# One comparison per rank, three route banks, weights on 128 partitions, and a new order of all calls, in a two-layer fusion kernel on eight cores

## The chip, the cores and the metric

The kernel runs on the 8 cores of one Trainium2 chip. Each core works on two of 16 independent samples and no core talks to another. The metric is the device time of the slowest core in microseconds (us). Beside the time of a run there is one profiled execution, whose page and trace are those of its slowest core, core 4.

## The reference, cut to what matters

For each sample the input is a 96 x 96 image and 128 text tokens of width 64. Written short:

```
h = concat(haar_resize(image) @ W + b, text)        # 64 + 128 = 192 tokens of 64
h = h + attention(layernorm(h))                     # keys = values = queries
x = layernorm(h)
w = x @ wr + br                                     # one route weight per token
selected = the 95 tokens of the 192 with the largest w (ties: the earlier one)
h = h + x + where(selected, w * (gelu(x @ w1 + b1) @ w2 + b2), 0)
x = layernorm(h)
h = h + window_attention(rmsnorm(rope(x @ wq.T)), rmsnorm(rope(x @ wk.T)), x @ wv.T) @ wo.T   # 16 query heads, 1 key head
x = layernorm(h); e = argmax(x @ router + rb)       # one of 32 experts
h = h + relu(relu(x @ W1[e] + b1[e]) @ W2[e] + b2[e])
```

## The kernel before, in words

The 384 tokens of a core lie in three tiles of 128 (tiles 0 and 1 are 128 tokens of one sample each, tile 2 holds the last 64 of both). Every engine runs its own list of calls, written out by hand at the end of its block, and waits on semaphores; there is no planner. A call is a small function of the step, for instance `scores(n, u)`, and n counts tiles in the order `ORDER = (0, 2, 1)`.

- SyncE issues the eight input loads (`ld_pix`, `ld_first`, `ld_txt`, `ld_q` for the weights of the second attention, `ld_route`, `ld_rope`, `ld_mask`, `ld_w`), and later two small DMAs per tile that copy the transposed row maxima `mT` into rows 63 and 127 of `hot`.
- First stage: image to tokens, `first_normed`, `first_transposed` into `xaT`, `first_scores`, `first_exponentials`, `first_contexts`, `attended`. Among these TensorE also does `centred(i)`, which subtracts the mean over the input width from the raw weights `w_raw`; VectorE splits the result in `split_weights(i)` into `w_hi` and `w_lo`.
- Routing: `routes` writes the route weight of every token along the rows of PSUM banks 0 and 6. `own_routes` takes each token's own weight from the diagonal (`wcol`). `ranks` makes two passes over each tile: `is_equal` times the table `before`, then `is_gt` plus that result, summed into `rank`. `first_hidden`, `gelu`, `first_bias` and `first_outputs` compute the feed-forward; `processed` adds it to `h`.
- Second attention: `residual_transposed`, `residual_high` and `residual_low` give the transposed input as two float32r parts; `queries(n, k)` and `keys_values(n)` multiply it by the weights. Then `query_rope` and `key_rope` (VectorE), `rotate` (GpSimd), `squares` (ScalarE, the sums by ScalarE or by `query_squares`), `query_roots`, `inverse_roots`, `scale`, `queries_transposed`, `high` and `low`, `scores`, `row_max`, `maxima_transposed`, `maxima` (ScalarE), the DMA into `hot`, `exponents`, `probabilities`, `contexts`, `reciprocals`, `normalised`, `contexts_transposed`, `projected`.
- Last stage: router, expert picks as a one-hot product, hidden layer, outputs.

`warm_...(n)` are n matmuls on the constant tile `idle`; their results are not used. The word "DVE" in the rows is VectorE, "ACT" ScalarE, "POOL" GpSimd, "PE" TensorE, "SPq" the queue of SyncE.

## Time and profile before

| | us |
|---|---|
| three runs: lowest, median, highest | 91.16, 93.06, 95.32 |
| the profiled execution, device time | 91.1 |
| span of its slowest core (4) | 89.3 |
| spans of the other seven cores | 86.4 to 87.5 |
| busy on core 4: PE, DVE, ACT, POOL | 73.3, 53.1, 41.6, 19.7 |

The device time is 1.8 us more than the span of the slowest core. A busy TensorE is not one at its peak: 13.1 us of its 73.3 are the warm matmuls. The share of an engine is a mean over stages that have different limits.

### The profile page before, as it was taken

Reading aid. Unit: us, or ns where it says so; the run is one execution under the profiler, and the core shown is the slowest. Engines: PE = TensorE matmul, PEld = TensorE weight load, DVE = VectorE, ACT = ScalarE, POOL = GpSimd, SP = SyncE. Lnnn points to the kernel's source line nnn. Section 1 sums busy time; section 2 is a strip of 40 time slices with the busy share of each in tenths; the row PEclk is TensorE's granted clock in tenths of the full one; section 3 lists DMA queues with packets and bytes.
Section 4 is the critical chain, followed back from the end, with each engine's and each line's share of the span. In section 5 each row is a group of like instructions: output and inputs, shape, how many; then the busy total and the mean of one; then the engine's idle time right before and its main releaser. Section 6 shows DMA issues by size and latency. Waiting matters only on the chain.

```text
span 89.3 us, 2209 instructions; the slowest of 8 cores (86.4 to 89.3 us)
## 1 busy us (share of the span) xinstructions
PE 73.3 (82%) x863; PEld 56.0 (63%) x863; DVE 53.1 (59%) x169; ACT 41.6 (47%) x134; POOL 19.7 (22%) x33
## 2 busy tenths in 40 slices
PE   3999986998945009985999798789899997889990
PEld 2853772856634008764778577767689887576980
DVE  5139537587899998998885407573016219472631
ACT  6014971254879995723811343342840381515210
POOL 4000294200057305993940000020000000000000
PEclk9999999999999985899655559999999999999999
DMA  1889930000000000000000000000000000000001
GB/s 37 126 218 321 330 124 0 0 4 0 7 0 4 0 0 0 0 0 0 2 2 0 0 0 11 0 0 2 2 7 0 7 0 7 0 0 4 0 7 44
DMA packets 1578, 2.83 MB, mean 32 GB/s; under 512 B 592, under 2 KB 1248, under 8 KB 1568
## 3 DMA queue, kind: packets, MB, share of 16 engines
q1 hardware_dynamic: 1568, 2.69, 11.3%
q8 instruction: 7, 0.11, 0.5%
q14 instruction: 3, 0.02, 0.1%
HBM read 2.57 MB, written 0.10 MB: 30 GB/s over the span
## 4 chain that ended last, share of the span: by engine, by line
PE 54%; DVE 25%; ACT 11%; issue 5%; DMA 2%; SPq 1%; DVEq 0%; ACTq 0%
PE pair L790 45%; PE pair L802 8%; ACT p L744 5%; DVE qa L516 4%; DVE qb L516 2%; DVE negm L548 2%; DMA hot<-mT 2%; DVE on L561 2%; ACT L636 1%; ACT oT L633 1%; DVE sums L343 1%; DVE qa L532 1%; DVE xhl L453 1%; DVE h L397 1%; DVE ssq L522 1%
## 5 line engine op out<-in xcount | busy, mean ns | idle before, releaser
L790 PE MATMUL pair<-idle 128*128 128x256 bf16 x82 | 13.1, 301 | 1.5 <-DVE idle L319 1.5
L744 ACT ACTIVATE p<-pair 128x1024 f32<-128x1024 f32 (+1 forms) x7 | 6.3, 901 | 12.5 <-PE pair L790 12.5
L790 PEld LDWEIGHTS pair<-idle 128*128 128x128 bf16 x82 | 8.2, 108 | 3.6 <-DVE idle L319 1.5
L273 POOL TENSOR_TENSOR qa<-qa,qb 128x512 f32<-128x512 f32 x6 | 7.6, 1274 | 9.8 <-DVE qb L516 9.8
L548 DVE TENSOR_REDUCE negm<-pair 128x4 f32<-128x768 f32 (+2 forms) x8 | 7.6, 956 | 3.4 <-PE pair L790 3.4
L790 PE MATMUL pair<-vz,p 128*64 128x65 f32 x128 | 8.5, 226 | 0.5 <-DVE on L561 0.5
L790 PE MATMUL pair<-vx,p 128*64 128x65 f32 x128 | 8.6, 226 | 0.0
L790 PEld LDWEIGHTS pair<-vz,p 128*64 128x64 f32 x128 | 7.5, 141 | 1.4 <-issue 0.8
L554 DVE RECIPROCAL rec<-pair 128x5 f32<-128x5 f32 (+1 forms) x9 | 1.7, 189 | 10.9 <-PE pair L790 10.9
L790 PEld LDWEIGHTS pair<-vx,p 128*64 128x64 f32 x128 | 7.5, 140 | 0.4 <-issue 0.4
L723 ACT ACTIVATE sq<-pair 128x64 f32<-128x64 f32 x32 | 6.6, 237 | 0.5 <-DVE qb L516 0.4
L636 ACT ACT_TABLE_LOAD x5 | 6.4, 1283 | 0.8 <-PEq L1314 0.7
L633 ACT ACTIVATE oT<-pair 128x512 f32<-128x512 f32 x6 | 3.5, 599 | 6.6 <-PE pair L802 6.6
L723 ACT ACTIVATION_READ_ACCUMULATOR sq<-pair 128x1 f32 x32 | 6.5, 224 | 0.0
L790 PEld LDWEIGHTS pair<-kH,qH 64*128 64x128 f32 x48 | 4.2, 218 | 3.0 <-DVE negm L548 2.1
L790 PE MATMUL pair<-kH,qH 64*128 64x128 f32 (+2 forms) x48 | 5.1, 319 | 1.3 <-DVE negm L548 1.2
L802 PE MATMUL pair<-fst,qa 128*128 128x128 f32 x24 | 5.5, 382 | 0.0
L802 PE MATMUL pair<-fst,kk 128*128 128x128 f32 x3 | 0.9, 440 | 5.4 <-DVE kk L494 5.4
L802 PEld LDWEIGHTS pair<-fst,qa 128*128 128x128 f32 x24 | 4.2, 199 | 1.2 <-issue 0.9
L561 DVE TENSOR_TENSOR on<-pair,rec 128x320 f32<-128x320 f32 (+1 forms) x9 | 4.6, 514 | 0.3
L790 PE MATMUL pair<-w_hi,xhl 128*128 128x512 f32 (+1 forms) x9 | 3.6, 415 | 1.3 <-DVE xhl L453 1.3
L516 DVE TENSOR_TENSOR qa<-pair,rps 128x512 f32<-128x512 f32 x6 | 4.1, 683 | 0.0
(167 smaller groups left out, 160.4 us busy)
## 6 DMA issues: line engine op xcount, KB each, us to landing
wts<-weights SPq DMA_DIRECT2D x1, 960.0 KB, 8.7
rts<-route SPq DMA_DIRECT2D x1, 481.0 KB, 5.7
w_raw<-wqkv SPq DMA_DIRECT2D x1, 320.0 KB, 4.8
mk_raw<-masks SPq DMA_DIRECT2D x1, 224.0 KB, 6.7
rps<-ropes SPq DMA_DIRECT2D x1, 208.0 KB, 5.9
fst<-first SPq DMA_DIRECT2D x1, 132.0 KB, 2.3
h<-txt SPq DMA_DIRECT2D x1, 96.0 KB, 3.4
hot<-mT SPq DMA_DIRECT2D x6, 4.0 KB
```

Of the source, the lines that this page charges most:

```text
L273: gp.tensor_tensor(x, x, y[:, :, ::-1], ALU.add).then_inc(q["rot_pool"], 1)
L343: ins = ve.bn_stats(sums[:, n, t, :], src[:, t, :])
L516: ins = ve.tensor_tensor(dst[:, t, 8 * k:8 * k + 8, :].rearrange("q h (i c) -> q h i c", c=2), x, angle[:, t, :, :].unsqueeze(1).broadcast ...
L548: ve.tensor_reduce(negm[:, t, :, f, lo:lo + pairs], src, AX_X, ALU.max, negate=True).then_inc(c["s_dve"], 1)
L554: ve.reciprocal(rec[:, v, 0:src.shape[1]], src[:, :, D]).then_inc(c["rec_dve"], 1)
L561: ve.tensor_tensor(dst, src[:, :, 0:D], rec[:, v, 0:w].unsqueeze(2).broadcast_to([P, w, D]), ALU.mult).then_inc(c["o_dve"], 1)
L633: return ac.activation(dst, src, ACT.Copy)
L636: ac.activation(scrap[:, n:n + 1], zeros[:, 0:1], function)
L723: ins = ac.activation(sq[:, k, cols], src[:, cols], ACT.Square, accum_out=ssq[:, ORDER[n], 8 * k + h:8 * k + h + 1])
L744: ac.activation(dst, src, ACT.Exp).then_inc(c["e_act"], 1)
L790: return pe.matmul(dst, lhsT, rhs, start=start, stop=stop, skip_group_check=True)
L802: return pe.transpose(dst, src, ident)
```

## The change

- `ranks(t)` makes one pass per tile, (row - own) > `before`, where the table `before` now holds -2^-126 for earlier tokens and 0 for others. `own_routes(t)` and `routes(t)` are calls per tile, and each tile has a PSUM bank of its own (0, 7, 6). `selected` forms `wsel` once.
- On TensorE `first_hidden(0)` runs ahead of the routes; so Gelu, with the table load ahead of it on ScalarE, is released earlier. On ScalarE the load of the square root's table stands ahead of `residual_high(0)` and no longer behind it. The load of the exponential's table written by hand in the second attention is gone; an automatic one takes its place.
- `w_raw` is 128 partitions x 768 columns (384 KB) in place of 64 x 1280 (320 KB). `centred(0)` and `centred(1)` read its lower and its upper half and stand both between `first_transposed(1)` and `first_scores(0)`; before, `centred(0)` stood ahead of `first_transposed` and the other 512 columns came after `first_contexts`. The key's 128 columns are `keys_centred`, ahead of `first_contexts`.
- The two DMAs per tile into `hot` are one. The table `idle` has 256 columns and not 512.
- The order of the calls is new on all four engines. `one_hots` and `far_rounded` of GpSimd move behind `rotate(0, 1)`; TensorE's `warm_route(8)` between the two `first_hidden` and `warm_mid(1)` in the last stage are gone.
- New switches (`SQUARES_FIRST`, `ROPE_ORDER`, `KEY_SQUARES_FIRST`, sums by GpSimd) are in the code and are all set to what was done before.

```diff
-        B_ROWS, B_COLS, B_TOK, B_XT1, B_S01, B_S2, B_CTX, B_XT2 = range(8)
-        B_ROUTE, B_ROUTE2, B_H1, B_Y, B_CW = 0, 6, (2, 4), 5, (1, 3, 7)
+        B_ROWS, B_COLS, B_TOK, B_XT1, B_S01, B_S2, B_CTX, B_XT2 = 0, 1, 2, 0, 4, 5, 6, 7
+        B_ROUTE, B_H1, B_Y, B_CW = (0, 7, 6), (2, 4), 5, (1, 3, 7)
...
-        B_MT, B_C, B_X, B_WO = (7, 7, 2), (6, 7), (0, 1), (2, 3)
+        B_MT, B_C, B_X, B_WO = (4, 2, 2), (6, 7), (0, 1), (2, 3)
...
                 sp.wait_ge(c["mt_act"], n + 1)
-                for g in range(2):
-                    row = 64 * g + 63
-                    sp.dma_start(hot[row:row + 1, ORDER[n], :, :, :].bitcast(F32).rearrange("o f h t -> o (f h t)"),
-                                 mT[8 * g:8 * g + 8, n, :].bitcast(F32)).then_inc(m_row[f"m_row{n}"], 16)
+                sp.dma_start(hot[63:P:64, ORDER[n], :, :, :].bitcast(F32).rearrange("o f h t -> o (f h t)"),
+                             mT[:, n, :].bitcast(F32)).then_inc(m_row[f"m_row{n}"], 16)
...
-            masks_rounded(), one_hots(), sums_of_inputs(), rotate(0, 0), rotate(0, 1), rotate(1, 0), values(), scale(1, 0)
-            rotate(1, 1), diagonal_low(), rotate(2, 0), scale(2, 0), rotate(2, 1), diagonal_high(), repaired(0), far_rounded()
+            masks_rounded(), sums_of_inputs(), rotate(0, 0), rotate(0, 1), far_rounded(), one_hots(), values(), diagonal_low()
+            rotate(1, 0), scale(1, 0), rotate(1, 1), rotate(2, 0), rotate(2, 1), diagonal_high(), scale(2, 0), repaired(0)
...
-            def ranks():
-                ve.wait_ge(a["wcol_dve"], 1)
-                for t in range(NT):
-                    ins = ve.scalar_tensor_tensor(eq[:, t, :], rows[t], wcol[:, t:t + 1], before[:, t // 2, :],
-                                                  ALU.is_equal, ALU.mult)
-                ins.then_inc(a["equal_dve"], 1)
-                ve.wait_ge(a["equal_dve"], 1)
-                for t in range(NT):
-                    ins = ve.scalar_tensor_tensor(eq[:, t, :], rows[t], wcol[:, t:t + 1], eq[:, t, :], ALU.is_gt, ALU.add,
-                                                  accum_out=rank[:, t:t + 1])
-                ins.then_inc(a["rank_dve"], 1)
+            def ranks(t):
+                ve.wait_ge(a["wcol_dve"], t + 1)
+                ve.scalar_tensor_tensor(over[:, t, :], rows[t], wcol[:, t:t + 1], before[:, t // 2, :], ALU.subtract,
+                                        ALU.is_gt, accum_out=rank[:, t:t + 1]).then_inc(a["rank_dve"], 1)
```

Of VectorE's order the middle part:

```diff
-            deviation(), key_rope(), query_rope(1, 1), norm_weights(), keys_rotated(), inverse_roots(0), key_squares()
-            query_rope(2, 0), keys_scaled(), scale(0, 0), values(), scale(0, 1), inverse_roots(1), keys_low(), query_rope(2, 1)
-            query_squares(2, 0), low(0, 0), scale(1, 1), row_max(0, 0), query_squares(2, 1), row_max(0, 1), inverse_roots(2)
-            low(0, 1), row_max(1, 0), value_ones(), low(1, 0), row_max(1, 1), low(1, 1), scale(2, 1), row_max(1, 2), row_max(1, 3)
...
+            split_weights(0), split_key_weights(), attended(), second_normed(), split_weights(1), norm_weights(), own_routes(0)
+            own_routes(1), ranks(0), own_routes(2), ranks(1), ranks(2), selected(), processed(), residual_low(0), moments()
+            residual_low(1), query_rope(0, 0), residual_low(2), query_rope(0, 1), key_rope(), keys_rotated(), query_rope(1, 0)
+            key_squares(), query_rope(1, 1), keys_scaled(), deviation(), inverse_roots(0), values(), scale(0, 0), scale(0, 1)
+            keys_low(), query_rope(2, 0), query_rope(2, 1), low(0, 0), inverse_roots(1), row_max(0, 0), query_squares(2, 0)
+            row_max(0, 1), low(0, 1), scale(1, 1), row_max(1, 0), query_squares(2, 1), row_max(1, 1), inverse_roots(2), low(1, 0)
+            row_max(1, 2), scale(2, 1), value_ones(), row_max(1, 3), low(1, 1), low(2, 0), reciprocals(0, 0), row_max(2, 0)
```

Of ScalarE's order:

```diff
-            second_inputs(), gelu(0), gelu(1), residual_high(0), load_set(ACT.Sqrt, 2), residual_high(1), residual_high(2)
+            second_inputs(), gelu(0), gelu(1), load_set(ACT.Sqrt, 2), residual_high(0), residual_high(1), residual_high(2)
...
-            high(1, 0), maxima(0), load_set(ACT.Exp, 1), high(1, 1), probabilities(0, 0), probabilities(0, 1), maxima(1)
+            high(1, 1), query_roots(2), probabilities(0, 0), maxima(1), probabilities(0, 1), high(2, 0), high(2, 1)
...
-            contexts(0, 1), probabilities(2, 0), contexts(1, 0), probabilities(2, 1), contexts(1, 1), deviation(3, part(0), 1)
+            probabilities(2, 0), probabilities(2, 1), contexts(1, 0), contexts(1, 1), deviation(3, part(0), 1), contexts(2, 0)
```

Of TensorE's order:

```diff
-            centred(0), first_transposed(0), first_transposed(1), centred(1), warm_first(3), first_scores(0), first_scores(1)
-            warm_first(4), first_contexts(), warm_first(9), centred(2), second_transposed(), warm_route(7), routes()
-            first_hidden(0), warm_route(8), first_hidden(1), first_bias(), first_outputs(0), first_outputs(1), warm_hidden(1)
...
+            warm_pixels(12), rows(), warm_tokens(2), columns(), warm_tokens(2), tokens(), warm_tokens(8), first_transposed(0)
+            first_transposed(1), centred(0), centred(1), first_scores(0), first_scores(1), keys_centred(), first_contexts()
+            warm_route(2), warm_route(4), warm_first(3), warm_first(7), warm_first(5), second_transposed(), warm_route(3)
+            first_hidden(0), routes(0), routes(1), routes(2), first_hidden(1), first_bias(), first_outputs(0), first_outputs(1)
...
+            queries(2, 1), queries_transposed(0, 0), queries_transposed(0, 1), warm_scores(6), scores(0, 0), warm_exponents(8)
+            scores(0, 1), queries_transposed(1, 0), maxima_transposed(0), scores(1, 0), queries_transposed(1, 1)
+            warm_exponents(3), scores(1, 1), exponents(0, 0), scores(1, 2), queries_transposed(2, 0), scores(1, 3)
+            exponents(0, 1), maxima_transposed(1), queries_transposed(2, 1), contexts(0, 0), scores(2, 0), exponents(1, 0)
+            contexts(0, 1), scores(2, 1), exponents(1, 1), contexts(0, 2), exponents(1, 2), contexts_transposed(0, 0)
+            contexts_transposed(0, 1), maxima_transposed(2), contexts(1, 0), contexts(1, 1), exponents(2, 0), contexts(1, 2)
```

## Rows read from the trace of the kernel before

**Rows 1.** Spans and mean granted TensorE clock of two of the cores.

```profile
core 4: 89.3 us, clock 0.924
core 7: 86.4 us, clock 0.961
```

**Rows 2.** Busy time by stretch, core 4: PE, PEld, DVE, ACT, POOL, then granted clock.

```profile
41.00:42.00 1.00, 0.22 (x4) 0.04 (x2) 0.79 (x3) 0.76 (x2) 0.00 (x0) 1.00 0.00 0
...
44.00:54.00 10.00, 9.50 (x66) 7.23 (x67) 4.40 (x6) 3.56 (x8) 1.62 (x3) 0.53 0.01 2
```

**Rows 3.** The chain that ended last, core 4, then core 7: start, us, what.

```profile
41.21 0.70 DVE negm L548
...
53.42 0.64 SPq L233
...
54.10 1.77 DMA hot<-mT
...
87.21 0.23 DVE o_sb L615
...
41.50 0.69 DVE negm L548
...
54.35 1.03 ACT p L744
...
84.30 0.22 DVE o_sb L615
```

**Rows 4.** Timeline of the first stage on core 4; last row from core 5.

```profile
6.99 1.12 PE L790 MATMUL pair<-w_raw 64*128 64x512 f32 x2
...
7.89 0.54 DVE L356 TENSOR_SCALAR xa<-h,mv,rs 128x64 f32<-128x64 f32 x2
...
9.57 1.22 PE L790 MATMUL pair<-xaT 64*64 64x128 f32 x24
...
10.73 0.47 ACT L663 ACTIVATE pA<-pair 128x384 f32<-128x384 f32 x1
...
8.37 1.12 PE L790 MATMUL pair<-w_raw 64*128 64x512 f32 x2 [0.67 <-DMA w_raw<-wqkv]
```

**Rows 5.** Timeline of the routing stage, core 4.

```profile
16.66 2.07 PE L790 MATMUL pair<-xfT,rts 65*64 65x128 f32 x26
...
18.56 1.04 PE L790 MATMUL pair<-idle 128*128 128x256 bf16 x8
...
18.81 1.28 ACT L676 ACT_TABLE_LOAD   x1 [2.32 <-PE pair L790]
...
20.10 1.05 ACT L676 ACTIVATE h1T<-pair,rts 128x384 f32<-128x384 f32 x2
...
20.73 1.04 PE L790 MATMUL pair<-rts,h1T 128*64 128x64 f32 x24
...
21.22 0.16 DVE L438 SCALAR_TENSOR_TENSOR wsel<-rank,wcol 128x3 f32<-128x3 f32 x1
...
21.93 0.67 DVE L445 SCALAR_TENSOR_TENSOR h<-pair,wsel,hx 128x64 f32<-128x64 f32 x3 [0.55 <-PE pair L790]
```

**Rows 6.** Timeline of the second attention's start, core 4.

```profile
22.61 0.27 ACT L633 ACTIVATE xhl<-pair 64x128 fp32r<-64x128 f32 x1 [1.45 <-PE pair L802]
22.89 1.28 ACT L636 ACT_TABLE_LOAD   x1
...
33.51 0.90 PE L802 MATMUL pair<-fst,kk 128*128 128x128 f32 x3 [5.40 <-DVE kk L494]
```

**Rows 7.** Groups by form, DVE, core 4: busy us, mean ns | idle before.

```profile
L532 DVE TENSOR_TENSOR qa<-qa,rq 128x512 f32<-128x512 f32 x4 | 3.1, 766 | 0.0
...
L522 DVE TENSOR_REDUCE ssq<-sq 128x8 f32<-128x512 f32 x2 | 1.3, 673 | 0.0
```

**Rows 8.** Timeline of GpSimd, core 4.

```profile
11.62 2.74 POOL L255 CAST hot<-fold 128x3072 fp32r<-128x3072 f32 x1
...
36.75 1.28 POOL L273 TENSOR_TENSOR qa<-qa,qb 128x512 f32<-128x512 f32 x1
```

More of the change, by code:

```diff
@@ L32 @@
 FAR = 2.0 ** 100
+LEVEL = -2.0 ** -126
 PIXEL_COLS = dict(resize=32, img=PAIR * IMG)
@@ L111, in early_fusion @@
         xf, xfT, hx = sb("xf", [P, NT, D]), sb("xfT", [D + 1, PT]), sb("hx", [P, NT, D])
-        wcol, eq, rank, wsel = sb("wcol", [P, NT]), sb("eq", [P, NT, T]), sb("rank", [P, NT]), sb("wsel", [P, NT])
+        wcol, over, rank, wsel = sb("wcol", [P, NT]), sb("over", [P, NT, T]), sb("rank", [P, NT]), sb("wsel", [P, NT])
         diag, h1T = sb("diag", [P, NT, P]), sb("h1T", [P, 2, PT])
@@ L615, in outcome @@
                 ve.scalar_tensor_tensor(o_sb[:, p, :], o, 0.0, hC[:, p, :], ALU.max, ALU.add).then_inc(d["out_dve"], 1)
-            ones(), side_ones(), grids(), first_moments(0), tokens(), first_moments(1), first_normed(0), first_normed(1)
-            split_weights(0), split_weights(1), attended(), second_normed(), split_weights(2), own_routes(), ranks(), processed()
-            residual_low(0), moments(), query_rope(0, 0), residual_low(1), residual_low(2), query_rope(0, 1), query_rope(1, 0)
@@ L624, in _ @@
[L624 to L628 removed]
+            side_ones(), ones(), grids(), first_moments(0), tokens(), first_moments(1), first_normed(0), first_normed(1)
@@ L809, in centred, with keys_centred @@
                     pe.wait_ge(a["grid_dve"], 1)
-                elif i == 2:
-                    pe.wait_ge(a["xT1_act"], 1)
-                mm(dst, w_raw[:, 1152:1280], w_raw[:, cols], True, True).then_inc(up["cw_pe"], 1)
+                mm(bank[B_CW[i]], w_raw[h, 640:768], w_raw[h, 0:512], True, True).then_inc(up["cw_pe"], 1)
+            def keys_centred():
+                pe.wait_ge(ld["ld_q"], 16)
+                mm(bank[B_CW[2]][:, 0:128], w_raw[0:D, 640:768], w_raw[0:D, 512:640], True, True).then_inc(up["cwk_pe"], 1)
             def warm_pixels(n):
@@ L1210, in _ @@
-            residual_transposed(0), warm_hidden(7), residual_transposed(1), queries(0, 0), queries(0, 1), residual_transposed(2)
-            queries(1, 0), queries(1, 1), keys_values(0), queries(2, 0), keys_values(1), keys_values(2), keys_transposed()
-            queries(2, 1), queries_transposed(0, 0), queries_transposed(0, 1), warm_scores(7), scores(0, 0)
-            queries_transposed(1, 0), warm_exponents(8), scores(0, 1), scores(1, 0), maxima_transposed(0), warm_exponents(5)
-            queries_transposed(1, 1), scores(1, 1), queries_transposed(2, 0), scores(1, 2), exponents(0, 0), scores(1, 3)
@@ L1215, in _ @@
-            exponents(0, 1), queries_transposed(2, 1), maxima_transposed(1), contexts(0, 0), contexts(0, 1), scores(2, 0)
-            exponents(1, 0), scores(2, 1), exponents(1, 1), contexts(0, 2), maxima_transposed(2), exponents(1, 2)
-            contexts_transposed(0, 0), contexts_transposed(0, 1), exponents(2, 0), contexts(1, 0), contexts(1, 1), contexts(1, 2)
+            warm_pixels(12), rows(), warm_tokens(2), columns(), warm_tokens(2), tokens(), warm_tokens(8), first_transposed(0)
+            first_transposed(1), centred(0), centred(1), first_scores(0), first_scores(1), keys_centred(), first_contexts()
```

171 lines of the change are left out of this document (100 added, 71 removed).

## The prediction

> **What bounds the kernel now.** I read the spans of the cores first. Seven cores end within 86.4 to 87.5 us; core 4 needs 89.3 and has the lowest mean clock [rows 1]. It is the one that sets the time of the profiled execution (91.1, 1.8 more than its span). Then the busy time by stretch: from 44 to 54 us core 4 has a granted clock of 0.53, so it runs at the lower level of 1.2 GHz, right after a stretch in which its TensorE was busy only 22% [rows 2]. The chain that ended last prices this. From the second `row_max` (a negm row) to the last output core 4 needs 87.21 - 41.21 = 46.0 us, core 7 without that second drop 84.30 - 41.50 = 42.8 [rows 3]. So 3.2 us of core 4 are this drop. The rest of the chain has four parts: the first stage, which on some cores starts with the landing of `w_raw` [rows 4]; TensorE in the routing stage [rows 5]; VectorE in the start of the second attention, whose groups there had no idle time ahead of them [rows 7], while TensorE waits 5.40 us for the scaled keys [rows 6]; and from 46 us on TensorE and ScalarE in turn, with one DMA of 1.77 us behind an issue of 0.64 [rows 3]. I price the change in each of these parts, on a core like 4 or 7, and on one like 5.
>
> **First stage: dearer by 1.05 us, or by 0.25.** Each `centred` is two matmul instructions of 1.12 us together. Before, one of them ran ahead of the transposes of `xa`, in time that was partly free, since `xa` was written only until 7.89 + 0.54 = 8.43 us. Now both stand between those transposes and the scores. The transposes end at the same 8.8 us on core 4; two `centred` then end at about 10.9, and the scores start there and not at 9.57 [rows 4]. The exponential waits for the first two thirds of the 1.22 us of scores, so it starts near 11.78 and not at 10.73. The former start was set by the table load on ScalarE, not by the scores; that cover of some 0.3 us is used up. So +1.05. `keys_centred` (0.5 us) stands ahead of the contexts, but ends just as the exponentials do. On core 5 the old kernel started `centred` at 8.37, when `w_raw` had landed, and its transposes waited [rows 4]; the new one doesn't wait there, and the loss shrinks by 0.8 to +0.25. The 64 KB more of `w_raw` are hidden, as it may land until 8.8. Twelve warm matmuls in place of ten, and the two times two in place of three, come out at about zero (-0.1 to +0.2).
>
> **Routing stage: cheaper by 0.8 us.** TensorE is the longest here: from 16.66 it runs 26 instructions of routes and first hidden half, 8 warm matmuls, the other half, the bias and the outputs, until about 21.8; the selection is ready at 21.22 + 0.16 = 21.38, 0.4 us sooner [rows 5]. The 8 warm ones took 1.04, of which 0.86 are not overlapped. They go. Taken alone that would not help, because the second Gelu ends at 21.15 and the outputs follow it. But with `first_hidden(0)` first the Gelu table's load starts 1.35 us earlier relative to the stage's start: the load of 1.28, then 0.52 for each Gelu, end before TensorE has passed the bias. TensorE is then through after about 4.3 us in place of 5.1. The rank work loses three passes of about 0.36 us and starts with the first bank; it ends after some 3.9 us, before the outputs. So of its saving of about 1 us nothing reaches the end: it has to be there so that the 0.8 can be had. Bounds for the stage: nothing (if ranks or Gelu still end last) to -1.2.
>
> **Table of the square root.** Before, the load of 1.28 stood behind the first `residual_high` and held the other two until its end at 24.17 [rows 6]. Now it stands in the gap between the second Gelu and the first `residual_high`, which is 22.61 - 21.15 = 1.46 us before and about 1.8 after. The load and its small dummy (about 0.2) fit with 0.3 to spare. If not, up to 0.3 us show. What is gained, tiles 1 and 2 of the input over 1 us earlier, frees `query_rope` from a short wait only, as VectorE is the one that's full. The Trainium skill, ScalarE: Activation LUTs, "What ACT_TABLE_LOAD costs", says that a switch costs 1.28 us of load and 1.38 us of drain, 2.66 together. By that the first `residual_high` would come 0.9 us late and the whole gain of the stage be gone. The trace shows a load of 1.28 and the next instruction on ScalarE 0.02 us behind it (18.81 + 1.28 to 20.10) [rows 5], so it speaks for the shorter price.
>
> **VectorE up to the second `row_max`: cheaper by 1.4 us.** From `processed` (21.93) to that point core 4 needs 19.3 us [rows 5, 3], nearly all VectorE work. The new order takes out of it one `scale` (0.77) and one `query_squares` (0.67), which go behind the point [rows 7], and the norm weights (about 0.4), which go into the wait ahead of the routes: -1.85. It adds a wait of about 0.25 for the scores that can only start after the first `row_max`, and some 0.2 elsewhere. Note that only the norm weights are really gone; the others come back below. Keys are ready about 1.6 us earlier, and TensorE's idle 5.4 us [rows 6] shorten to about 5, so I expect the same low clock behind them as before and no gain from that side.
>
> **From there to the first `exponents` of tile 2: +0.1.** On core 7 this takes 54.35 - 1.23 - 41.50 = 11.6 us [rows 3]. The two moved operations come back (+1.44), one `low` (0.68) leaves, and the single DMA saves one issue of 0.64 [rows 3]. `maxima_transposed(1)` comes sooner behind the last `row_max`, since its TensorE work is arranged otherwise, but `scores(2, 0)` now stands ahead of `exponents(1, 0)` and waits for `high(2, 1)`. So the DMA is landed when the matmuls are not yet free to start, and about 0.6 of its gain are lost. The automatic load of the exponential's table comes just ahead of `probabilities(0, 0)`; the next that waits for it is `exponents(0, 1)`, 1 us behind, so it costs nothing; without that cover, 1.28.
>
> **The rest: +0.15.** `contexts(0, 1)` and `scores(2, 1)` both stand between two `exponents` (+0.35), a transpose of the maxima moves behind the last `exponents` of tile 2 (+0.15). `probabilities(2, 1)` ahead of the context copies gives 0.2, and one warm matmul less in the last stage 0.15. I leave bounds of -0.6 and +0.8, as such a schedule is summed.
>
> **The sum.** Core 4: 1.05 - 0.8 - 1.4 + 0.1 + 0.15 = -0.9 us. Cores like 5: -1.7. For core 4 with its second drop: 89.3 - 0.9 = 88.4, device time 90.2. That is 1.0% below the profiled 91.1. The profiled execution lies at the lower end of the three runs (91.16 to 95.32), and their median is 2.0 above it. For a median of the new kernel I add 1.0: 91.2.
>
> **Rivals.** *No second drop.* If no core has the second drop, the slowest of before would have been 87.5 in the table of spans, a core of the kind of core 5; less 1.7 that is 85.8, and with 0.3 for the spread of the others 86.1, device time 87.9 (median near 88.9). For it: the stretch of 41 to 42 us with 22% [rows 2] was a wait for two `row_max` in a row, and the new order puts transposes of queries and maxima between these waits. Against it: VectorE still sets the pace there, so the holes are about as long in sum, and the same code had the drop on one core and not on core 7 [rows 1]. The Trainium skill, TensorE: Matmul & The Clock Gate, "What's actually happening", says that the point at which the clock changes differs from run to run of one kernel; if so, seven cores without and one with the drop is what this order gives, and the next order may give none or two. Chance 0.30.
>
> *It does not do what it says.* The rank pass is shorter, but nothing waits for it; the first stage takes back what the routing stage gives, and VectorE's list is only permuted. Then the time stays: 91.1, between 90.6 and 91.8 for the profiled, median near 92 to 93. Chance 0.15.
>
> *GpSimd becomes the bound: slower.* `one_hots` took 2.74 us at 11.62, when GpSimd had nothing else to do. Now it runs behind `rotate(0, 1)`, and behind it in the queue stand `values`, `diagonal_low`, `rotate(1, 0)` (1.28) [rows 8] and `scale(1, 0)`. By the durations of before the last ends 16.9 us after `processed`; `queries_transposed(1, 0)` on TensorE wants it at 17.9, with `maxima_transposed(0)` and `scores(1, 0)` queued behind. So the slack is 1 us. If the cast and its followers are stretched beside a busy VectorE, each us over that is a us of the end; from 1.9 us of stretching on the change is a loss, at 3.7 it is 2% slower (device time near 93, median 94). Against it: the rotations ran beside a full VectorE at 1.28 with little spread. Chance 0.13.
>
> The forecast itself has 0.42. Two per cent (1.8 us) is about what a measurement of this kernel can tell from no change. Faster by more: nearly all of the first rival, and a fifth of the forecast's spread: 0.40. Slower by more: the third rival and a little: 0.14. The range goes from the first rival's 87.9 to 93.4, just short of the third's.
>
> **What would show it.** Right: scores on `xaT` start near 10.9 us; in routing TensorE is without warm matmuls and the outputs end 4.3 us behind the first routing matmul, after `wsel`; the first `residual_high` follows its predecessor's release without waiting for the table; from `processed` to the second `row_max` 17.9 us; one DMA issue per tile and its landing before `exponents(1, 0)` could start; the cast into `hot` beside VectorE's work still near 2.7. Wrong: a late `scale(1, 0)` as releaser of TensorE; a clock of 0.5 in another place or on more cores; the contexts of the first stage starting more than 1.3 us later than now.

## The result, and the profile after

| | before | after |
|---|---|---|
| device time, median of 4 runs (lowest to highest) | 92.66 us (91.16 to 95.32) | 86.91 us (86.86 to 88.66) |
| the profiled execution, device time | 91.1 us | 86.86 us |
| its slowest core | core 4, 89.3 us | core 1, 85.1 us |
| its fastest core | 86.4 us | 83.6 us |

The change makes the kernel faster: ratio 0.9475, 95% interval 0.934 to 0.961. In a later comparison on another chip it was 0.9476 (0.943 to 0.952). The prediction said 91.2, with a range down to 87.9: it was too slow by 4.3 us, and the time lies outside the range. Some executions of any of these kernels are in a slower state, in which the cores of a die show a lower clock than the others or the whole time is some per cent longer; ratios, and the device times of a run below, are those of its other executions unless all are named.

The spans of the cores come first. Five cores end at 83.6 or 83.7, and the other three, of which two stand here, carry an excess of up to 1.5 us that is the clock's (shown further down).

```profile
core 0: 83.6 us, clock 0.956
core 1: 85.1 us, clock 0.960
...
core 4: 84.8 us, clock 0.940
```

So there are two questions: why did an undisturbed core get faster by 2.8 us (core 7 from 86.4 to core 0 at 83.6), and why did the excess of the slowest core shrink from 2.9 us to 1.5?

For the first, core 0's timeline at the points that the prediction used (start, duration, engine, line). The w_raw and pA rows answer to [rows 4], the table load, `wsel` and `h` to [rows 5], kk to [rows 6], negm and p to [rows 3]; the cast into `hot` of [rows 8] is in its new place.

```profile
8.34 1.13 PE L820 MATMUL pair<-w_raw 64*128 64x512 f32 x4
...
9.40 1.22 PE L820 MATMUL pair<-xaT 64*64 64x128 f32 x24
10.36 0.47 ACT L689 ACTIVATE pA<-pair 128x384 f32<-128x384 f32 x1
...
16.16 2.91 PE L820 MATMUL pair<-xfT,rts 65*128 65x384 f32 x28 [0.25 <-ACT xfT L659]
...
17.15 1.28 ACT L702 ACT_TABLE_LOAD   x1 [1.05 <-PE pair L820]
...
18.45 1.30 ACT L702 ACTIVATE h1T<-pair,rts 128x384 f32<-128x384 f32 x2
...
19.79 0.16 DVE L460 SCALAR_TENSOR_TENSOR wsel<-rank,wcol 128x3 f32<-128x3 f32 x1
...
20.52 0.67 DVE L467 SCALAR_TENSOR_TENSOR h<-pair,wsel,hx 128x64 f32<-128x64 f32 x3 [0.57 <-PE pair L820]
...
26.20 1.26 POOL L285 TENSOR_TENSOR qa<-qa,qb 128x512 f32<-128x512 f32 x1 [0.35 <-DVE qb L542]
26.68 0.99 DVE L505 TENSOR_TENSOR ka<-ka,kb 128x192 f32<-128x192 f32 x1
27.40 0.74 POOL L276 CAST far<-wts 128x512 fp32r<-128x512 f32 x1
28.49 2.74 POOL L267 CAST hot<-fold 128x3072 fp32r<-128x3072 f32 x1
30.44 1.46 DVE L518 SCALAR_TENSOR_TENSOR kk<-ka,rk,wqk 128x128 f32<-128x128 f32 x3
...
31.95 0.90 PE L832 MATMUL pair<-fst,kk 128*128 128x128 f32 x3 [6.20 <-DVE kk L518]
...
39.29 0.69 DVE L574 TENSOR_REDUCE negm<-pair 128x8 f32<-128x512 f32 x1 [0.34 <-PE pair L820]
...
51.65 1.02 ACT L774 ACTIVATE p<-pair 128x1024 f32<-128x1024 f32 x1 [1.93 <-PE pair L820]
...
67.75 0.29 DVE L593 TENSOR_TENSOR hC<-pair,h 128x128 f32<-128x128 f32 x1 [3.29 <-PE pair L820]
```

Cut at these points, with core 4 and core 7 of before beside it (from the second `row_max` on core 7 alone, as core 4 has its second drop there):

| stretch, us | before | after | moved | predicted |
|---|---|---|---|---|
| start to the first routing or hidden product | 16.66 (core 4), 16.94 (core 7) | 16.16 | -0.50 | +1.05 |
| from there to `processed` | 5.27 | 4.36 | -0.91 | -0.8 |
| to the second `row_max` | 19.28 | 18.77 | -0.51 | -1.4 |
| to the first `probabilities` of the next tile | 12.85 | 12.36 | -0.49 | +0.1 |
| to `residual`, and on to `outcome` | 16.15 + 13.80 | 16.10 + 13.72 | -0.13 | +0.15 |
| sum | | | -2.5 | -0.9 |

Against core 7 the first line is -0.78, which gives the 2.8. From core to core the later stretches repeat within 0.05 us wherever TensorE had no additional time at the low clock, with one exception. While it waits for the keys, TensorE gets the low clock on every core, and the stretch to the second `row_max` depends on when this ends: 7 us at the low level lie from 30.3 to 37.2 us on core 7 of before and from 32.6 to 39.6 on core 0, and the stretch takes 19.28 us on core 7 but 20.12 on core 0 (19.27 to 20.12 over the eight cores; after the change 18.76 to 18.82, on core 1 19.11). The table has cores at the short end. So single stretches are read below, where device times with their few per cent of spread could not tell.

### The profile page after: what moved, and what is told of

Same layout as the page of the kernel before. It is cut to its first block, busy times and chain, and to the rows that moved or that the text cites. A ratio compares the mean times of both kernels' runs of the same rounds, so it can differ in the third digit from the quotient of the medians.

```text
span 85.1 us, 2172 instructions; the slowest of 8 cores (83.6 to 85.1 us)
## 1 busy us (share of the span) xinstructions
PE 69.9 (82%) x848; PEld 51.9 (61%) x848; DVE 52.8 (62%) x166; ACT 41.4 (49%) x133; POOL 20.3 (24%) x33
## 4 chain that ended last, share of the span: by engine, by line
PE 60%; DVE 21%; ACT 8%; issue 6%; POOL 1%; DVEq 0%; POOLq 0%; ACTq 0%
PE pair L820 50%; PE pair L832 10%; DVE negm L574 4%; DVE qb L542 3%; ACT p L774 2%; DVE qa L542 2%; DVE on L587 2%; ACT L662 2%; POOL qa L295 1%; DVE sums L360 1%; DVE xhl L475 1%; DVE kk L518 1%; DVE h L420 1%; DVE mv L364 1%; ACT qH L659 1%
## 5 line engine op out<-in xcount | busy, mean ns | idle before, releaser
L820 PE MATMUL pair<-idle 128*128 128x256 bf16 x67 | 12.2, 338 | 1.2 <-DVE idle L336 1.2
L820 PEld LDWEIGHTS pair<-idle 128*128 128x128 bf16 x67 | 7.4, 119 | 3.2 <-DVE idle L336 1.2
L832 PE MATMUL pair<-fst,qa 128*128 128x128 f32 x24 | 4.5, 330 | 1.1 <-POOL qa L295 0.7
L659 ACT ACTIVATE qH<-pair 128x512 fp32r<-128x512 f32 x6 | 3.4, 599 | 3.6 <-PE pair L832 3.6
L820 PE MATMUL pair<-kH,qH 64*128 64x128 f32 (+2 forms) x48 | 4.5, 290 | 0.9 <-DVE negm L574 0.3
L820 PEld LDWEIGHTS pair<-kH,qH 64*128 64x128 f32 x48 | 3.3, 186 | 2.8 <-DVE negm L574 1.5
L564 DVE TENSOR_TENSOR qL<-pair,qH 128x512 fp32r<-128x512 f32 x6 | 4.0, 672 | 1.0 <-ACT qH L659 1.0
L832 PEld LDWEIGHTS pair<-fst,qa 128*128 128x128 f32 x24 | 3.3, 168 | 2.2 <-POOL qa L295 0.9
```

What stands on the lines that cost most here:

```text
L564: ve.tensor_tensor(dst, src, high, ALU.subtract).then_inc(q["lo_dve"], 1)
L659: return ac.activation(dst, src, ACT.Copy)
L820: return pe.matmul(dst, lhsT, rhs, start=start, stop=stop, skip_group_check=True)
L832: return pe.transpose(dst, src, ident)
```

## Experiments

"Stage", "stretch" and "first hidden state" mean the cuts of the table, and `h` is the moment of the first hidden state. All kernels start from the changed one unless it says otherwise.

**E1: the raw weights on 64 partitions again.**

```diff
-                mm(bank[B_CW[i]], w_raw[h, 640:768], w_raw[h, 0:512], True, True)
+                mm(bank[B_CW[i]], w_raw[:, 1152:1280], w_raw[:, 512 * i:512 * i + 512], True, True)
...
```

(The tile `w_raw` and its input have the layout of before too.)

> The changed kernel with the raw query weights back on 64 partitions; the order of all calls stays. Theory A (the two matmuls `centred(0)` and `centred(1)` run side by side in the array since their operands lie on partitions 0 to 63 and 64 to 127): the two take 2 x 1.1 us again instead of 1.13 us together, the first scores start at 10.5 to 10.9 instead of 9.40 us, and the first hidden state stands 0.8 to 1.1 us later than in the changed kernel (20.52 on core 0), at 21.3 to 21.6; the device time is about 87.8. Theory B (the gain of the first stage comes from elsewhere, the earlier landing of a smaller transfer or the order on TensorE): one matmul still takes 0.56 us, the scores start at 9.4 and the hidden state stands at 20.5; 86.9.

Core 2, whose weights start at the same 8.34 us as on core 0 of the changed kernel:

```profile
8.34 1.98 PE L820 MATMUL pair<-w_raw 64*128 64x512 f32 x4
...
10.26 1.22 PE L820 MATMUL pair<-xaT 64*64 64x128 f32 x24
11.19 0.49 ACT L689 ACTIVATE pA<-pair 128x384 f32<-128x384 f32 x1 [0.74 <-PE pair L820]
```

Theory A holds: the same four instructions take 1.98 us instead of 1.13, and the exponential starts at 11.19 instead of 10.36. With its operands on partitions 0 to 63 and 64 to 127, the second product costs next to nothing: one alone takes 1.12 us [rows 4]. The first hidden state stands at 21.38 us, 0.86 later, as expected. The Trainium skill, TensorEngine Tiling (Array Packing), "Key Properties", has it that tiles of the array operate independently and are tied to partitions; 1.13 against 1.98 us agrees with it.

**E2: the ranks in two passes again, tile by tile.**

```diff
-                ve.scalar_tensor_tensor(over[:, t, :], rows[t], wcol[:, t:t + 1], before[:, t // 2, :], ALU.subtract,
-                                        ALU.is_gt, accum_out=rank[:, t:t + 1])
+                ve.scalar_tensor_tensor(over[:, t, :], rows[t], wcol[:, t:t + 1], before[:, t // 2, :],
+                                        ALU.is_equal, ALU.mult)
+                ve.scalar_tensor_tensor(over[:, t, :], rows[t], wcol[:, t:t + 1], over[:, t, :], ALU.is_gt, ALU.add,
+                                        accum_out=rank[:, t:t + 1])
```

> The changed kernel with the ranks counted in two passes for each tile (the equality times the table, then the comparison plus that), all else unchanged. If the ranks are now hidden behind the layers (the prediction's step): the selected weights come 1.1 us later (about 21.0 instead of 19.95 us on core 0), 0.65 us behind the end of the second layer at 20.35, and the first hidden state is 0.5 to 0.7 us later, 21.1; device time 87.4. If the saved passes had been on the path in full: 1.1 us later, 21.6. If VectorE had 1 us of room: no change, 20.5.

Core 0, whose routing stage starts at 16.40 us:

```profile
21.39 0.16 DVE L463 SCALAR_TENSOR_TENSOR wsel<-rank,wcol 128x3 f32<-128x3 f32 x1
...
21.59 0.67 DVE L470 SCALAR_TENSOR_TENSOR h<-pair,wsel,hx 128x64 f32<-128x64 f32 x3
```

The routing stage took 5.19 us instead of 4.36, with `wsel` 0.20 ahead of `processed` instead of 0.73. The selection came 1.35 later (three passes of 0.42 and their waits), of which 0.83 showed; I had expected 0.5 to 0.7. The device times were 87.8 and 88.0 us. The prediction's step stands: with the hidden layers' chain shortened, the one pass is what lets its gain be had.

**E3: all routing products ahead of `first_hidden(0)`. E7: the same, and Gelu's table loaded earlier still.**

```diff
-            first_hidden(0), routes(0), routes(1), routes(2), first_hidden(1)
+            routes(0), routes(1), routes(2), first_hidden(0), first_hidden(1)
```

and in E7 also

```diff
-            second_inputs(), gelu(0), gelu(1)
+            load_set(ACT.Gelu_apprx_tanh, 3), second_inputs(), gelu(0), gelu(1)
```

> The changed kernel with all three products of the routing ahead of the hidden layer of the first tile on TensorE, as before the change. Theory A (what ended the routing stage was TensorE's chain of hidden layers, and the change took the routes' wait out of it): Gelu's first tile starts one route pair later, 0.3 to 0.5 us, and the first hidden state is 0.3 to 0.5 us later, about 20.9; the ranks come earlier. Theory B (VectorE's ranks end the stage): the first hidden state stands at 20.5 or earlier.

> The kernel of the third experiment (the three routing products ahead of the first hidden layer, whose routing stage took 5.27 us instead of 4.36) with one more edit: a dummy Gelu on ScalarE ahead of the eviction of `xfT`, so that the Gelu table's load of 1.28 us lies before the stage. Theory A (the early first hidden layer gains because it lets the table load start, which follows that layer's product): the stage is back to 4.3 to 4.5 us, of which the dummy may cost 0.2 ahead of it. Theory B (it gains through TensorE's own order): 5.2 again.

ScalarE on core 4, first of E3, then of E7:

```profile
18.41 1.28 ACT L702 ACT_TABLE_LOAD   x1 [2.20 <-PE pair L820]
...
19.70 1.05 ACT L702 ACTIVATE h1T<-pair,rts 128x384 f32<-128x384 f32 x2
...
21.53 0.67 DVE L467 SCALAR_TENSOR_TENSOR h<-pair,wsel,hx 128x64 f32<-128x64 f32 x3 [2.32 <-PE pair L820]
```

```profile
14.30 1.28 ACT L662 ACT_TABLE_LOAD   x1
...
18.38 1.23 ACT L702 ACTIVATE h1T<-pair,rts 128x384 f32<-128x384 f32 x2 [2.22 <-PE pair L820]
...
20.39 0.67 DVE L467 SCALAR_TENSOR_TENSOR h<-pair,wsel,hx 128x64 f32<-128x64 f32 x3 [1.22 <-PE pair L820]
```

E3's stage starts at 16.26 us and took 5.27, the value of before: this one swap gives back the whole 0.91, twice what I had expected. The removed warm matmuls alone are thus worth nothing here, as the prediction had it. E7's stage starts at 16.22 and took 4.17. Between them only the load's place differs, so what `first_hidden(0)` in front bought is that the table load, which is queued behind the wait for that product, can start 1.16 us earlier (0.99 us behind the start of the stage in the changed kernel, 2.15 in E3). With the load ahead of the eviction of `xfT`, in a wait for transposes, the swap isn't needed. Theory A of E7 holds; the stage is 0.19 better than in the changed kernel, and the device times were 86.4 and 86.6.

**E5: `one_hots` back behind `masks_rounded`. E6: both collisions taken away.**

```diff
-            masks_rounded(), sums_of_inputs(), rotate(0, 0), rotate(0, 1), far_rounded(), one_hots(), values()
+            masks_rounded(), one_hots(), sums_of_inputs(), rotate(0, 0), rotate(0, 1), far_rounded(), values()
```

and E6, with one edit on VectorE

```diff
+            masks_rounded(), sums_of_inputs(), one_hots(), far_rounded(), rotate(0, 0), rotate(0, 1), values()
...
-            key_rope(), keys_rotated(), query_rope(1, 0)
+            key_rope(), query_rope(1, 0), keys_rotated()
```

> The changed kernel with `one_hots` on GpSimd back behind `masks_rounded`, where it stood before the change; all other engines unchanged. Theory A (a VectorE instruction with two inputs in SBUF waits until GpSimd's running instruction ends, so the cast into `hot`, 28.49 to 31.23 us, holds `keys_scaled`): the three instructions of `kk` take 0.88 us together as before the change and not 1.46, the keys come 0.6 us earlier, and from `processed` to the second `row_max` it is 18.2 us instead of 18.77; `keys_rotated` (0.99 us beside `rotate(0, 1)`) stays at 0.99. The first stage may lose 0.1 us, as the cast lies beside VectorE's work there. Spans of undisturbed cores 83.1 instead of 83.6. Theory B (`kk` is slower for another reason, such as its operands or bank): 1.46 us again and no change.

> The changed kernel with both collisions taken away: `one_hots` and `far_rounded` behind `sums_of_inputs`, where GpSimd is idle, and on VectorE `keys_rotated` behind `query_rope(1, 0)`, so that `rotate(0, 1)` has ended. Theory A: `kk` 0.88 us, the key rotation 0.35 instead of 0.99; from `processed` to the second `row_max` 17.6 to 17.9 us, which is the prediction's 17.9; undisturbed cores 82.5 to 82.8, and this beats the changed kernel by about 1 us. If VectorE isn't what sets this stretch but TensorE's scores: 18.3 or more. If the wsel or own-route operations are now held by the cast (they run from 17.7 to 19.9 us): the first hidden state later than 20.52.

E5, core 1, where `kk` is 0.87 us and the key's rotation still 0.99:

```profile
26.00 1.26 POOL L285 TENSOR_TENSOR qa<-qa,qb 128x512 f32<-128x512 f32 x1 [0.36 <-DVE qb L542]
26.48 0.99 DVE L505 TENSOR_TENSOR ka<-ka,kb 128x192 f32<-128x192 f32 x1
...
30.25 0.87 DVE L518 SCALAR_TENSOR_TENSOR kk<-ka,rk,wqk 128x128 f32<-128x128 f32 x3
```

E6, core 2:

```profile
16.33 2.74 POOL L267 CAST hot<-fold 128x3072 fp32r<-128x3072 f32 x1
16.56 2.56 DVE L430 TENSOR_SCALAR wqk<-rps 128x64 f32<-128x64 f32 x1
...
29.12 0.35 DVE L505 TENSOR_TENSOR ka<-ka,kb 128x192 f32<-128x192 f32 x1
31.04 0.87 DVE L518 SCALAR_TENSOR_TENSOR kk<-ka,rk,wqk 128x128 f32<-128x128 f32 x3
```

In E5 theory A holds: `kk` takes 0.87 us, and on core 1, which ends at 82.8, the stretch to the second maximum is 18.19 us (-0.58, as expected, and no loss in the first stage). On the other seven cores of this profile the stretch takes 18.54 to 18.75, so most of the gain doesn't arrive there; the low clock of the wait for the keys ends later on them or they had an early drop. The device time was 87.1 to 88.0, and six of the profile's cores have a mean clock of 0.918 to 0.936. In E6 the durations are those of theory A, and the stretch is 17.42, lower than my 17.6. But the cast, moved to what looked like GpSimd's idle time, held the small scaling of the norm weights, which takes 0.18 elsewhere, for 2.56 us; own routes and ranks were late and the routing stage took 5.63 (the last of the three outcomes written down). On six cores TensorE then got the low clock right after; no core ended before 83.5, and the device time was 89.76, so the spans that theory A expected didn't come. The Trainium skill, SBUF — State Buffer, "Who interferes with whom", says that VectorE and GpSimd share a port pair, that a VectorE operation with two inputs in SBUF contends with a GpSimd one that reads SBUF, and that one in a 2-port mode contends too, where the second to start "fully blocks". The trace agrees: in all three cases the GpSimd instruction started first; `ka` and `kk` have two SBUF inputs, `wqk` has one and is a tensor_scalar; `wqk` ends 0.05 us behind the cast, `ka` 0.21 behind the rotation (core 0 of the changed kernel), and the last of the three instructions of `kk` 0.67 behind the cast. The products of `query_rope`, with one input in PSUM, keep their 0.67 us beside the same cast. In which mode `wqk` ran no row shows.

**E4: the first half of the changed kernel, the second half of before.** From the first hidden states on, the orders of all engines, the banks of `mT` and the two DMAs per tile are those of before.

> The changed kernel up to the first hidden states, and from there the order of the calls, the banks of mT and the two transfers for each tile of the kernel before. Theory A (the first stage and the routing give 1.5 to 2.0 us, the rest of the orders gives 1.0): hidden states at 20.5 on core 0, from there to the second maximum 19.3 us as before, from there to the first exponentials of the next tile 12.8 us; spans of undisturbed cores 84.7, device time 88.0, unless the second clock drop comes in its long form (then 3 us more on that core). Theory B (the order of the second half, not the first, keeps the clock from dropping a second time): the long drop of 10 us at about 43 to 54 us shows on one core or more here as in the kernel before, and not in the changed kernel; device time 89 to 91. Theory C (the drop is drawn by chance, whatever the order): it shows in neither or in both over the rounds.

Undisturbed cores 84.8, `h` at 20.65, then 19.27, 12.85, 16.15 and 13.81: the sum holds to 0.1, and about 1.6 us of the 2.8 are the first half's. Ratio to before 0.962 (0.953 to 0.971), device time 88.9. Its one second drop, 7 us at the low level, cost 1.86 us; it is told with E8 to E10.

**E12: two DMAs per tile again.** (`sp.dma_start` in a loop over `g`, and the wait for 32.) **E13: the square root's table behind `residual_high(0)`.**

> The changed kernel with two DMAs for each tile from `mT` into `hot` instead of one; all else unchanged. In the changed kernel the DMA of the second tile is issued at 48.31 us (0.51 us), and the first matmul of `exponents(1, 0)` starts at 50.50, right behind `scores(2, 0)`. If the one DMA lands only just in time (theory A), a second issue of about 0.5 us makes that matmul 0.3 to 0.5 us late, and the stretch from the second maximum to those exponentials takes 12.7 to 12.9 us instead of 12.36. If it has been hidden behind `scores(2, 0)` anyway (theory B, nearest to the prediction's step, which had 0.6 of its saving lost): 12.36 as before. Undisturbed cores 84.0 or 83.6.

> The changed kernel with the load of the square root's table back behind the first `residual_high`. The prediction had the load hidden where the change put it, and little gained, as VectorE is full. Theory A: the other two tiles of the input come 1.0 to 1.3 us later, the first query product with them, and the second maximum up to 0.4 us later (18.77 becomes 18.8 to 19.2 from the first hidden state). Theory B (the keys need all three tiles, and the keys are what TensorE waits for): a full 1 us later, 19.8. The first hidden state and the first `residual_high` stay where they are in both.

E12, core 1, with the matmul of `exponents(1, 0)`, which started at 50.50 behind the scores before:

```profile
39.34 0.69 DVE L576 TENSOR_REDUCE negm<-pair 128x8 f32<-128x512 f32 x1 [0.34 <-PE pair L822]
...
50.96 0.50 PE L822 MATMUL pair<-qH,kH 64*128 64x512 f32 x2 [0.22 <-DMA hot<-mT]
...
52.20 1.02 ACT L776 ACTIVATE p<-pair 128x1024 f32<-128x1024 f32 x1 [2.43 <-PE pair L822]
```

The stretch took 12.86 us instead of 12.36, that of before (12.85): the whole -0.49 is the single DMA, and theory A is right. The two issues end 0.8 us later than the one (1.31 against 0.51), and 0.5 of it shows. So with two DMAs the landing ends the wait; with one TensorE goes on behind `scores(2, 0)` without a wait.

E13, core 2:

```profile
20.53 0.67 DVE L467 SCALAR_TENSOR_TENSOR h<-pair,wsel,hx 128x64 f32<-128x64 f32 x3 [0.57 <-PE pair L820]
...
39.60 0.69 DVE L574 TENSOR_REDUCE negm<-pair 128x8 f32<-128x512 f32 x1 [0.34 <-PE pair L820]
```

The stretch took 19.07 us instead of 18.77 (also on core 6): the table's place is worth 0.3 us. The first `residual_high` starts at 21.20 with either place, so the load was hidden where the prediction had it.

**E8: late start (E1 and E3 together). E9: the kernel before, once more. E10: the kernel before with the weights' layout alone.** E8's edits are shown above; E9 has none; E10:

```diff
-                mm(dst, w_raw[:, 1152:1280], w_raw[:, cols], True, True).then_inc(up["cw_pe"], 1)
+                h, cols = ((slice(0, 64), slice(0, 512)), (slice(0, 64), slice(512, 640)), (slice(64, 128), slice(0, 512)))[i]
+                mm(dst, w_raw[h, 640:768], w_raw[h, cols], True, True).then_inc(up["cw_pe"], 1)
```

> The changed kernel with two of the above undone at once: one half of the partitions for the raw weights, and the routing products first. Its second half is that of the changed kernel, but starts 1.7 us later, at 22.2 us, as in the kernel before. On the granted clock. Theory A (the long second drop of 3.2 us on some core in every execution of the kernel before belongs to the moment at which the second attention starts): spans of some cores of 88.3 or more in most executions, undisturbed cores 85.3. Theory B (it belongs to the old order of the second half): no core over 87, undisturbed cores 85.3. The kernel with the new first half and the old second half had undisturbed cores at 84.8 and its slowest at 86.8 to 87.6.

> The kernel before, unchanged, profiled once more, to see what the cores are like whose span is about 90.4 us at a mean clock of 0.96 (in 11 of 14 timed executions of the kernel before at least one core had a span 2.7 us or more over the shortest at a clock of 0.94 or more, in none of 25 of the kernels with the raw weights on 128 partitions, in 5 of 8 with them on 64). Theory A (clock rising late): on such a core TensorE's clock rises at 14 us or later instead of at 4.5 to 7.3 us, the matmuls of the first stage are long, and the first hidden state stands 3 us late; from there on the core is like the others. Theory B (second drop): the hidden state stands at 22 to 23 us on all cores, and such a core loses its 3 us between 43 and 54 us.

> The kernel before with one part of the change alone: the raw query weights in two halves of 128 partitions. The order of all calls stays, so that the two large matmuls of the weights have other work between them and can't run side by side. Theory A (the layout by itself, through the landing of the weights, takes the late rise of the clock away): no core 2.7 us over the shortest at a clock of 0.94 or more; device time 88.5 to 91. Theory B (the late rise goes only with the order, as two short products in a row leave no time in which TensorE waits or runs at the low clock): such cores in most executions as before, device time 92 to 93. On either, undisturbed cores as before, 86.2 to 87.3, or up to 0.8 less where `w_raw` was waited for.

E9, one kernel and one execution: core 0 (span 87.1 us), then core 6 (90.4 us).

```profile
7.83 1.12 PE L790 MATMUL pair<-w_raw 64*128 64x512 f32 x2 [1.06 <-DMA w_raw<-wqkv]
...
10.18 1.22 PE L790 MATMUL pair<-xaT 64*64 64x128 f32 x24
11.34 0.47 ACT L663 ACTIVATE pA<-pair 128x384 f32<-128x384 f32 x1
```

```profile
7.89 2.07 PE L790 MATMUL pair<-w_raw 64*128 64x512 f32 x2
...
12.15 2.18 PE L790 MATMUL pair<-xaT 64*64 64x128 f32 x24
13.74 0.49 ACT L663 ACTIVATE pA<-pair 128x384 f32<-128x384 f32 x1 [0.96 <-PE pair L790]
...
18.05 1.12 PE L790 MATMUL pair<-w_raw 64*128 64x512 f32 x2
```

The same two instructions take 2.07 us on core 6 and 1.12 on core 0, and 1.12 on core 6 too from 18 us on: up to about 17 us its TensorE runs at the lower level (1.2 GHz), and `processed` is at 26.25 instead of 22.54. Theory A of E9 holds. The mean clock of such a core is high (0.962), and the view of the granted clock gives 1.00 for these first 17 us on both cores: it doesn't show this part. The durations show what the column hides. The profiled execution on which I had built my prediction had no such core. Counted over the executions of E1 to E15, of their comparisons with before, and of the changed kernel's result, by the sign of such a core (2.7 us or more over the execution's shortest, at a mean clock of 0.94 or more):

| kernels | layout of the weights | order | executions with such a core |
|---|---|---|---|
| before (36 in comparisons, 1 in E9) | 64 | old | 32 of 37 |
| E10 | 128 | old | 1 of 4 |
| E1, E8 | 64 | new | 5 of 8 |
| after, E2 to E7, E11 to E15 (E4: new first half) | 128 | new | 0 of 51 |

The sign misses a core that also has a long second drop: the E10 execution of 95.5 us has one of 93.6 us at a clock of 0.927, 7.2 over its shortest, more than either part costs alone in any profile here of a kernel with the old order, so 1 of 4 is the least. E10's profiled execution has two such cores (`h` at 26.25), and its four device times are 90.1 to 95.5, so the layout alone doesn't end it; E1 and E8 show that the order alone doesn't either. In E8 theory A's figure came true (91.5 in three of four executions), but for another cause than it named: its core 6 has the weights at 8.87 with 3.78 us and `h` at 27.23, 4.8 later than core 0 of the same profile, which ends 4.7 earlier (86.8); so the difference of these two lies ahead of `h`, and there is no long second drop. With layout and order both new the scores take their usual 1.22 us on every core of every profile, and start at 10.74 at the latest, so by then the clock is up; a late case is core 1 of the changed kernel, whose four w_raw instructions take 1.94 us and whose exponential is at 11.67.

The second drop is the other part. Before, core 4 of the profiled execution lost 3.2 us to it [rows 2]. Core 4 after (PE, PEld, DVE, ACT, POOL busy, then the granted clock):

```profile
38.00:41.00 3.00, 2.03 (x22) 1.50 (x21) 2.66 (x5) 0.74 (x2) 3.00 (x4) 1.00 0.00 0
41.00:45.00 4.00, 3.69 (x24) 2.76 (x23) 2.67 (x4) 2.19 (x3) 2.80 (x3) 0.57 0.01 2
45.00:49.00 4.00, 3.26 (x27) 2.12 (x23) 3.68 (x9) 1.02 (x1) 1.04 (x1) 1.00 0.00 0
```

It is over after 4 us and costs 1.2. In the profiles of kernels with the new second half a drop at this place came on 19 cores and always had this short form (1.0 to 1.8 us lost from the second `row_max` on); with the old second half it lasted 7 to 10 us on all four cores where it came (1.9 to 3.2 us lost). But on eight other cores with the new second half the first stretch at the low clock, that of the wait for the keys, lasted 10 us and not 7, which cost 1.2 to 1.3. And four cases don't prove that the order does it.

**E11: three edits together. E14 and E15: the changed kernel and E7's kernel side by side.** E11 is E7 plus E5's order on GpSimd and E6's on VectorE.

> The changed kernel with three edits of the experiments above together: the Gelu table loaded ahead of the eviction of `xfT` with the routing products first (-0.2 us by the measured stage of 4.17), `one_hots` back behind `masks_rounded` (-0.58 by the measured stretch of 18.19), and `keys_rotated` behind `query_rope(1, 0)` (-0.64 by its own duration of 0.99 against 0.35; the kernel with both collisions gone had the stretch at 17.42). Sum by these: spans of undisturbed cores 83.6 - 0.2 - 1.35 = 82.05. The device time depends on the clock: 85.3 to 86.0 if the late rise and short second drop stay as in the changed kernel (1.3 to 1.5 us on its slowest core), 86.9 to 88 if the early drop at 19 to 27 us that two of these kernels showed comes with it.

> The changed kernel itself, once more, beside the next one on the same chip. Undisturbed cores 83.6, device time of undisturbed executions 86.9; no core more than 2.7 us over the shortest at a mean clock of 0.94 or more (the late rise of the clock of the kernel before).

> The kernel of the seventh experiment (routing products first, Gelu's table loaded ahead of the eviction of `xfT`) once more, beside the changed kernel. By its routing stage of 4.17 us against 4.36 it is 0.2 us faster on an undisturbed core, 83.4; device time 86.5 to 86.7 against 86.9.

E11's stages came as summed where the clock was full: 4.17, and 17.73 instead of 18.77 (0.3 less gain than expected; the key's rotation, with `far_rounded` still beside it, takes 0.47 and not 0.35, which is 0.12 of it). That is the stretch on core 1. On core 4 it took 18.45, at a mean clock of 0.959: the low clock of the wait for the keys lies there from 29.8 to 36.7 us, on core 1 from 27.7 to 34.6. The fastest core ends at 82.4 to 82.9 in three of the six executions, and at 83.5 or 83.6, as in the changed kernel, in the other three. The device times were 87.2 to 88.3, no better than the changed kernel's: cores with 0.90 as mean clock come with it, two of them at the low level from 18 to 28 us in its profile. About 1 us of saved work didn't reach the end.

E14 repeated the changed kernel: 83.6 for undisturbed cores, and 86.9 to 87.8 as device time, up to 0.9 more than expected, with a drop of its own on three cores of the profile (here core 4):

```profile
16.00:20.00 4.00, 3.68 (x34) 2.22 (x34) 3.11 (x15) 2.17 (x3) 0.59 (x1) 1.00 0.00 0
20.00:27.00 7.00, 6.53 (x51) 4.92 (x51) 4.77 (x22) 3.37 (x10) 0.20 (x1) 0.53 0.00 1
```

E15 had no drop there on any core of its profile, and 86.31 and 86.64 us: ratio to before 0.937 (0.935 to 0.940), against 0.948 (0.943 to 0.952) for the changed kernel on the same chip. That is 1.1% better, of which 0.2 us are the stage; the rest goes with the missing early drop, which is seen and not proved to be the cause: the first profile of the changed kernel had no early drop either. And this rests on two executions. The other four took 88.4 to 89.4, each with a core at a mean clock of 0.906 to 0.934, so over all six the median is 88.6 against 87.6 over the six of E14. By its best executions it is the fastest version of this study; that it is faster in general isn't shown.

## Why the prediction was wrong

Of the 4.3 us that 91.2 was too high, 1.6 are stages (-2.5 and not -0.9, nearly all of it the first stage), 1.7 the clock on the slowest core (its drop of 3.2 gone, 1.5 of another kind in its place), and 1.0 what was added for the median.

- **First stage, +1.05: wrong, and of the stages the step that failed most.** I took the two `centred` at 1.1 us each in a row, from 8.8 to 10.9. They take 1.13 together (E1: 1.98 on one half of the partitions). The stage shrank by 0.5, an error of 1.55 us: 1.04 of it is this pair, 0.46 that the pair could start at 8.34 and not at 8.8, as `xa` is ready 0.37 earlier than on core 4 of before (on core 2 of before it was as early, so this part need not be the change's). The row that showed 64 of 128 partitions in use was in [rows 4].
- **Routing, -0.8: right** (-0.91), through the cause that was named, the earlier load of Gelu's table (E3, E7), and with the ranks as a condition (E2). The load starts 1.16 us earlier in the stage; I had 1.35.
- **Square root's table: right**, hidden; worth 0.3 (E13). The following instruction was not held beyond the 1.28 us.
- **VectorE's stretch, -1.4: mis-sized,** -0.51. E5 and E6 give the missing part: `kk` waits 0.58 for the cast into `hot`, the key's rotation 0.64 for `rotate(0, 1)`, and without both the stretch is 17.42, below the predicted 17.9. The third rival looked at the same move of `one_hots`, but for GpSimd's own lateness, not for what it does to VectorE beside it.
- **From there to the next tile's exponentials, +0.1: wrong.** I let `scores(2, 0)` swallow 0.6 of the DMA's saving; E12 shows that it hides 0.3 of 0.8 and 0.5 is gained. The other terms were too dear: 1.44 for the two operations that come back, less 0.68, should have left +0.76, and E12, which has them all, takes the 12.86 of before. (The sum as written is also off: 1.44 - 0.68 - 0.64 is +0.1 with the DMA's gain counted in full; with 0.6 of it lost it is +0.7, and for the earlier maxima that might make up for it no figure stands.)
- **Rest, +0.15: near** (-0.13).
- **Clock: wrong twice, and together the largest part.** I kept the second drop in its 3.2 us form (it was the first rival, at 0.30, that took it away), and took the excess of the median over the profiled execution for noise that stays by half. By E9 and the count it was the late rise on a core or two; with the weights' layout and the new order together it is gone but for a remainder of up to 1.5 us; with one of the two alone it still came.

The sum for the slowest core: -2.5 of stages, -3.2 of second drop, +1.5 of the late rise on core 1, together -4.2 (89.3 to 85.1). The prediction had -0.9 and no change of clock. What stays open: why the low level lasts to 17 us on some cores and not on others, and whether the new order shortens the second drop.

## What to carry to other kernels

When two products use 64 rows each, put them on different halves of the partitions and back to back: the second is nearly free. When moving a GpSimd instruction, list what VectorE has beside it in the new place, also the small instructions: a 0.18 us scaling can become 2.56. And read a slow core by the durations of equal instructions, not by its mean clock, before taking the spread of the times for noise.

## What was unexpected of the hardware

- The saved microseconds and the clock aren't independent: E11's fastest cores are 0.7 to 1.2 us faster than the changed kernel's in three executions and no faster in the other three, and its device time isn't better. E6 and E14 have 7 us at the low level behind the routing stage on several cores, E11 10 us on two; the first profile of the changed kernel, the same program as E14, has none.
- A core whose clock rises late can show the highest mean clock of all (0.962 at 90.4 us, against 0.959 at 87.1).
